# Which engine subtracts the low part of h1 in the first part of a fused graph-layer and expert kernel

## The chip, the cores and the metric

The kernel runs on one core of one Trainium2 chip. The metric is the device time of one execution in microseconds, as the median of several runs.

## The reference, cut to what matters

x is (128, 128, 256), adj is (128, 128). A layer normalisation of x goes through a gated graph layer, and its result is added to x (call it x1). A second layer normalisation gives x2, which goes through eight experts of three linear layers. The experts are mixed by one softmax over the mean of x2, and the mix is added to x1.

```python
x1 = x + relu(msg_in + msg_out + msg_loop)          # of layernorm(x)
x2 = layernorm(x1)
w  = softmax(mean(x2, axis=0) @ Wr + br)
h1 = relu(bn(einsum('bfd,edh->bfeh', x2, W1) + b1)) # layer 1
h2 = relu(bn(einsum('bfeh,ehk->bfek', h1, W2) + b2))# layer 2
y  = einsum('bfeh,ehd->bfed', h2, Wo) + bo          # layer 3
out = x1 + einsum('bfed,fe->bfd', y, w)
```

Matrix products of the experts are made of three terms, w_hi*hi + w_lo*hi + w_hi*lo, in which hi is a value cast to float32r and lo is the value less its cast. So each activation needs a cast and a subtraction before the next layer.

## The kernel before, in words

**Tiles and units.** The batch is cut into 32 tiles of four rows (R = 512 columns, two chunks of 128 partitions). A unit u is one tile with one expert: u = 8 t + e. In the first part the softmax weights are not known yet, as they need the mean over all tiles. So the first part makes x1 and x2 of all 32 tiles and takes 120 units (15 tiles) through layers 1 and 2, whose result z2 is spilled to DRAM. The second part takes the other 17 tiles through all three layers and does layer 3 of the spilled ones.

**Slots and steps.** The first part is written as slots s = 0 to 31 (`slots`, `slot(k, j)` with s = 4 k + j), each with four steps i = 0 to 3. Every engine has its own program of the same slots. From s = 2 on a slot also takes four units, u0 to u0 + 3, one in each step. TensorE (PE) does in a step: layer 1 of unit u0 + i (12 matmuls); in steps 0 and 1 the messages of tile s (half p = i); in steps 0 and 1 of odd slots four transposes of x2; then layer 2 of the unit two steps back. In what follows u0' is the first unit of the next slot.

**What ScalarE (ACT) does.** `relu1` (line 585) evicts layer 1 in two halves to z1 or z1_odd. `gate_in` (L625) evicts the messages to t_ring. `x_hi` (L614) and `norm1` (L636) follow in some steps, `relu2` (L585 too) evicts layer 2. In step 3 `norm2` (L645) makes x2 of tile s in t_ring, as soon as POOL has its rstd and shift, and `sigmoid` (L654) the gates of the next tile. ACT works in order, so relu1 of u0' stands behind norm2.

**What VectorE (DVE) does.** In each step `split1_hi` (L851) casts z1 into h1h; it waits for both halves of relu1 and, as h1h has two buffers, for layer 2 of the unit two before. Behind the cast, by steps: step 0: `add_out` (L818), then the statistics of tile s + 2 (L783); step 1: `mean_var` (L794), `add_out`, in odd slots `x_lo` (L843), then `add_loop` (L827) and `make_x1` (L834); step 2: in odd slots `x_lo`, then the statistics of x1 (L783), six `gate_logits` (L808), `mean_var` of x1 (L794); step 3: six more `gate_logits`.

**What GpSimd (POOL) does.** In each step `split1_lo` (L487) subtracts: h1l = z1 - h1h. In step 0 `sum_x2` (L500) adds x2 of the tile before into acc, behind the wait for norm2 (`s_x2`). In step 1 `rsqrt` (L468 to L476) for x, in step 3 `rsqrt` for x1, which waits for mean_var of step 2. In step 2 of the slots with j = 1, `weight_lo` (L481) subtracts the low part of one block of weights.

**Who waits for whom around the change.** PE's layer 1 of a unit waits for relu1 of the unit before (`s_z1`, half by half). PE's messages of half 1 wait for gate_in and add_out of half 0 (`s_t1`, `s_t2`). PE's layer 2 waits for h1h and, before its third term, for h1l (`s_h1l`). relu1 waits for h1l of two units before, as z1 is reused. In the second part DVE already does cast and subtraction one behind the other (L851, L856).

Of the kernel before, what the change touches and what calls it, by code (L numbers as in the profile page):

```python
# [5 lines left out]
ALU = mybir.AluOpType  # L6
ACT = mybir.ActivationFunctionType
AX_X = mybir.AxisListType.X
F32 = mybir.dt.float32
# [7 lines left out]
def adj_ffn_kernel(  # L17
# [54 lines left out]
    with ExitStack() as ctx:  # L72
        def sb(name, shape, dt=F32):
            return ctx.enter_context(nc.sbuf_tensor(name, shape, dt))

        def sem(name):
            return ctx.enter_context(nc.semaphore(name))
# [27 lines left out]
        z1 = sb("z1", [P, HW])  # L105
        h1h = sb("h1h", [P, 2, HW], F32R)
        h1l = sb("h1l", [P, 2, HW], F32R)
# [20 lines left out]
        with ExitStack() as side_a:  # L128
            def sba(name, shape, dt=F32):
                return side_a.enter_context(nc.sbuf_tensor(name, shape, dt))  # L130
# [5 lines left out]
            z1_odd = sba("z1_odd", [P, HW])  # L136
# [85 lines left out]
        s_h1h = sem("h1_hi_ready")  # L222
        s_h1l = sem("h1_lo_ready")
# [27 lines left out]
        def some(n, top=None):  # L251

            return not isinstance(n, int) or (0 <= n and (top is None or n < top))
# [22 lines left out]
        def first_unit(k, j):  # L276

            return k * (RING * 4) + (j * 4 - LAG * 4)
# [9 lines left out]
        def w_cols(e):  # L288
            return slice(e * WCOLS, (e + 1) * WCOLS)
# [160 lines left out]
        @block.gpsimd  # L450
        def _(pool):
            nc.gpsimd.memset(ident[:], 0.0).then_inc(s_ident0, 1)
            nc.gpsimd.memset(ones[:], 1.0).then_inc(s_fill, 1)
            nc.gpsimd.memset(neg_half[:], -0.5).then_inc(s_fill, 1)
            nc.gpsimd.memset(neg_one[:], -1.0).then_inc(s_fill, 1)
            nc.gpsimd.memset(gate_b[:], 0.0).then_inc(s_fill, 1)
            pool.wait_ge(s_ident0, 1)
            nc.gpsimd.affine_select(out=ident[:], in_=ident[:], compare_op=ALU.not_equal, fill=1.0, base=0,
                                    pattern=[[-1, P]], channel_multiplier=1).then_inc(s_ident, 1)
            nc.gpsimd.memset(acc[:], 0.0).then_inc(s_acc, 1)  # L460
            pool.wait_ge(s_fill, 4)

            def rsqrt(which, i, mv, rstd, shift):

                pool.wait_ge(s_mv[which], i + 1)
                if some(i - 1):
                    pool.wait_ge(s_rs[which], i)
                nc.gpsimd.tensor_tensor(neg_mu[:, which], mv[:, :, 0], neg_one[:],  # L468
                                        ALU.mult).then_inc(s_step[which], 1)
                nc.gpsimd.tensor_scalar(var_eps[:, which], mv[:, :, 1], LN_EPS, None,  # L470
                                        ALU.add).then_inc(s_step[which], 1)
                pool.wait_ge(s_step[which], i * 3 + 2)
                nc.gpsimd.tensor_tensor(rstd, var_eps[:, which], neg_half[:, 0:Q],
                                        ALU.pow).then_inc(s_step[which], 1)
                pool.wait_ge(s_step[which], i * 3 + 3)
                nc.gpsimd.tensor_tensor(shift, neg_mu[:, which], rstd, ALU.mult).then_inc(s_rs[which], 1)  # L476

            def weight_lo(m, layer, cols, slot):

                pool.wait_ge(s_whi, m + 1)  # L480
                nc.gpsimd.tensor_tensor(w_lo[:, layer, cols], w_raw[:, slot, :],  # L481
                                        w_hi[:, layer, cols].bitcast(F32), ALU.subtract).then_inc(s_wlo, 1)

            def split1_lo(u, par, z):

                pool.wait_ge(s_h1h, u + 1)
                nc.gpsimd.tensor_tensor(h1l[:, par], z[:], h1h[:, par].bitcast(F32),  # L487
                                        ALU.subtract).then_inc(s_h1l, 1)

            def bn_rsqrt():  # L490
                pool.wait_ge(s_bnvar, 1)
                nc.gpsimd.tensor_tensor(bn_rstd[:].rearrange("p l c -> p (l c)"),
                                        bn_var[:].rearrange("p l c -> p (l c)"), neg_half[:],
                                        ALU.pow).then_inc(s_bnrstd, 1)

            def sum_x2(s, j):

                pool.wait_ge(s_x2, s + 1)
                pool.wait_ge(s_acc, s + 1)
                nc.gpsimd.tensor_tensor(acc[:], acc[:], t_ring[:, j % 2].rearrange("p q d -> p (q d)"),  # L500
                                        ALU.add).then_inc(s_acc, 1)

            def slot(k, j):
                s = k * RING + j
                u0 = first_unit(k, j)
                head = isinstance(s, int) and s < LAG
                for i in range(4):
                    if i == 3 and some(s):
                        if some(s - 2):

                            pool.wait_ge(s_x2, s - 1)
                        rsqrt(1, s, mv2[:, j % 2], rstd2[:, j % 2], shift2[:, j % 2])
                    if some(u0 + i):
                        split1_lo(u0 + i, i % 2, (z1, z1_odd)[i % 2])
                    if i == 1 and some(s + 2, NQ):
                        if some(s):

                            pool.wait_ge(s_h, s + 1)
                        rsqrt(0, s + 2, mv1[:, j % 2], rstd1[:, j % 2], shift1[:, j % 2])
                    if i == 0 and some(s - 1):  # L520
                        sum_x2(s - 1, j - 1)
                    if head and s >= -1:
                        m = 4 * (s + 1) + i
                        weight_lo(m, m % 2, w_cols(m // 2), m % WRING)
                    if isinstance(s, int) and s == LAG:
                        m = 12 + i
                        weight_lo(m, m % 2, w_cols(m // 2), m % WRING)
                    if head and s == 0 and i == 1:
                        bn_rsqrt()
                    if i == 2 and j == 1 and some(k - 1):  # L530
                        weight_lo(k + (NW - 1), 2, bass.ds((k - 1) * WCOLS, WCOLS), 0)
                    if i == 3 and j == 3 and isinstance(k, int) and k == NQ // RING - 1:
                        weight_lo(k + NW, 2, bass.ds(k * WCOLS, WCOLS), 0)

            slots(pool, slot)

            def residual(dst, done, loaded, n):

                pool.wait_ge(loaded, n)
                nc.gpsimd.tensor_tensor(dst[:], dst[:], bo_mix[:, None, :].to_broadcast([P, Q, D]),  # L540
                                        ALU.add).then_inc(done, 1)

            def tile(f, t, par, d):
                first = isinstance(f, int) and f == 0
                for e in range(E):
                    if first and e == 0:
                        sum_x2(NQ - 1, NQ - 1)
                    if e == 5:
                        if first:
                            pool.wait_ge(s_bo, 1)  # L550

                        residual(x1_in[par], s_res, s_x1in[par],
                                 f * 8 + (16 - 8 * (1 - par)))
                    if e == 7 and d is not None:
                        residual(x1_def, s_resd, s_x1d, d * 16 + 16)

            full_tiles(pool, tile)
# [179 lines left out]
        def _(dve):  # L737
# [108 lines left out]
            def split1_hi(u, par, z):  # L846

                dve.wait_ge(s_z1, u * KC + KC)
                if some(u - 2):
                    dve.wait_ge(s_l2, u * KC - KC)  # L850
                nc.vector.tensor_copy(h1h[:, par], z[:]).then_inc(s_h1h, 1)  # L851

            def split1_lo(u, par):

                dve.wait_ge(s_h1h, u + 1)
                nc.vector.tensor_tensor(h1l[:, par], z1[:], h1h[:, par].bitcast(F32),  # L856
                                        ALU.subtract).then_inc(s_h1l, 1)

            def slot(k, j):
                s = k * RING + j  # L860
                u0 = first_unit(k, j)
                tn = tile_of(k, j) + 1
                for i in range(4):
                    if i == 1 and some(s + 2, NQ):
                        stats_done(0, s + 2)
                    if some(u0 + i):
                        split1_hi(u0 + i, i % 2, (z1, z1_odd)[i % 2])
                    if i == 1 and some(s + 2, NQ):
                        mean_var(0, mv1[:, j % 2])
                    if i < 2 and some(s):  # L870
# [73 lines left out]
            def tile(f, t, par, d):  # L944
                first = isinstance(f, int) and f == 0
                for e in range(E):
                    u = t * E + e
# [10 lines left out]
                        nc.vector.tensor_reduce(neg_max[:], bank[:, 6, 0:E], AX_X, ALU.max,  # L958
                                                negate=True).then_inc(s_soft, 1)
                    split1_hi(u, e % 2, z1)  # L960
                    split1_lo(u, e % 2)
                    if first and e == 0:
                        dve.wait_ge(s_featT, 1)
                        nc.vector.tensor_scalar(featT[:], bank[:, 5, 0:D], 1.0 / B, None,
# [297 lines left out]
```

## Time and profile before

| | |
|---|---|
| median of 3 runs | 2410.81 us (2410.43 to 2413.39) |
| the profiled execution | 2412.44 us, of which the span of its trace is 2410.6 us |
| PE busy over the span | 98% |
| DVE, ACT, POOL busy | 72%, 43%, 27% |
| granted TensorE clock, mean | 0.99 |

The span runs from the first to the last instruction of the core. Engines work side by side, so busy shares do not add up; what counts for the time is the engine that is never without work, and what it waits for when it is.

### The profile page before, as it was taken

To read this page: it belongs to the slowest core of one execution; us is meant where nothing else is said; L and a number is where in the kernel's file an instruction comes from. 1 tells how busy PE (TensorE), PEld (TensorE's weight loads), DVE (VectorE), ACT (ScalarE), POOL (GpSimd) and SP (SyncE) were. 2 spreads that over 40 slices of the span, in tenths; PEclk is the share of its full clock that TensorE was granted. 3 is DMA by queue.
4 is the path that set the end of the run, shared out by engine and by line. 5 is a ranking of instruction groups with operands and counts; after the bars stand their busy time and mean duration, and the time that the engine had idled before them with its cause. 6 is when DMAs were issued, how large, how long until landed. Compare 5 with 4: busy or idle time off the path is not lost.

```text
span 2410.6 us, 31769 instructions
## 1 busy us (share of the span) xinstructions
PE 2353.6 (98%) x10329; PEld 1892.5 (79%) x10329; DVE 1735.4 (72%) x2878; ACT 1042.7 (43%) x1567; POOL 656.3 (27%) x476
## 2 busy tenths in 40 slices
PE   4899999999999999999999999999999999999998
PEld 2677777777777777888888888888888888888887
DVE  5666566666656655688878878878878878878876
ACT  2566666666666664433233233233233332332332
POOL 4666666666666651000000000000001000000000
PEclk7999999999999999999999999999999999999999
DMA  4343333343433332012222222222222222222221
GB/s 132 118 153 140 144 148 139 136 152 148 153 143 137 133 131 88 9 53 86 72 70 88 70 74 84 70 75 84 70 77 81 70 79 80 70 79 79 70 70 44
DMA packets 95489, 235.31 MB, mean 98 GB/s; under 512 B 8154, under 2 KB 48258, under 8 KB 95362
## 3 DMA queue, kind: packets, MB, share of 16 engines
q1 hardware_dynamic: 94066, 232.98, 27.4%
q8 instruction: 77, 1.26, 0.2%
q10 hardware_dynamic: 1296, 0.66, 0.1%
q14 instruction: 50, 0.41, 0.1%
HBM read 120.36 MB, written 113.25 MB: 97 GB/s over the span
## 4 chain that ended last, share of the span: by engine, by line
PE 94%; DMA 1%; ACT 1%; issue 0%; SPq 0%; DVE 0%; DVEq 0%; ACTq 0%
PE bank L1053 29%; PE bank L1055 29%; PE bank L1060 29%; PE bank L1042 4%; DMA x_in<-x_scratch 1%; PE bank L1029 1%; PE bank L1138 1%; PE bank L1045 1%; PE bank L1043 1%; ACT z L585 0%; SPq L316 0%; ACT t_ring L645 0%; PE bank L1162 0%; PE bank L1180 0%; DVE x_in L930 0%
## 5 line engine op out<-in xcount | busy, mean ns | idle before, releaser
L585 ACT ACTIVATE z<-bank,bn_shift,bn_scale 128x512 f32<-128x512 f32 x904 | 698.8, 779 | 1022.2 <-PE bank L1060 1022.1
L1053 PE MATMUL bank<-h1h,w_hi 128*128 128x512 f32 x1024 | 411.1, 402 | 1.5 <-ACT z L585 1.5
L851 DVE CAST h1h<-z 128x1024 fp32r<-128x1024 f32 x196 | 135.8, 693 | 383.4 <-PE bank L1060 379.8
L1053 PE MATMUL bank<-xh,w_hi 128*128 128x512 f32 x1024 | 400.2, 391 | 6.5 <-ACT z L585 4.7
L1055 PE MATMUL bank<-h1h,w_lo 128*128 128x512 f32 x1024 | 400.5, 391 | 0.0
L1055 PE MATMUL bank<-xh,w_lo 128*128 128x512 f32 x1024 | 399.4, 390 | 0.0
L1060 PE MATMUL bank<-xl,w_hi 128*128 128x512 f32 x1024 | 317.5, 391 | 5.3 <-DVE xl L843 5.3
L1060 PE MATMUL bank<-h1l,w_hi 128*128 128x512 f32 x1024 | 315.6, 389 | 0.0
L540 POOL TENSOR_TENSOR x_def<-x_def,bo_mix 128x1024 f32<-128x1024 f32 x15 | 41.1, 2742 | 816.8 <-DMA x_def<-x_scratch 816.8
L1053 PEld LDWEIGHTS bank<-xh,w_hi 128*128 128x128 f32 x1024 | 192.7, 188 | 49.1 <-issue 5.6
L1060 PEld LDWEIGHTS bank<-xl,w_hi 128*128 128x128 f32 x1024 | 192.9, 189 | 45.9 <-DVE xl L843 5.7
L1060 PEld LDWEIGHTS bank<-h1l,w_hi 128*128 128x128 f32 x1024 | 192.2, 188 | 42.2
L1055 PEld LDWEIGHTS bank<-xh,w_lo 128*128 128x128 f32 x1024 | 192.8, 188 | 39.8
L1053 PEld LDWEIGHTS bank<-h1h,w_hi 128*128 128x128 f32 x1024 | 192.6, 188 | 38.9 <-ACT z L585 1.9
L1055 PEld LDWEIGHTS bank<-h1h,w_lo 128*128 128x128 f32 x1024 | 192.7, 188 | 36.7
L1053 PE MATMUL bank<-h2h,w_hi 128*128 128x512 f32 x544 | 211.8, 389 | 0.9 <-DVE h2h L910 0.9
L1055 PE MATMUL bank<-h2h,w_lo 128*128 128x512 f32 x544 | 211.6, 389 | 0.0
L540 POOL TENSOR_TENSOR x_in<-x_in,bo_mix 128x1024 f32<-128x1024 f32 x17 | 51.5, 3029 | 546.6 <-DMA x_in<-x_scratch 516.4
L808 DVE CUSTOM_DVE_ANT_0 prod<-h_ring,gate_w,gate_b 128x256 f32<-128x256 f32 x384 | 186.9, 544 | 5.7 <-DVE bn L783 5.4
L1053 PE MATMUL bank<-h2dh,w_hi 128*128 128x512 f32 x480 | 186.7, 389 | 0.0
L1055 PE MATMUL bank<-h2dh,w_lo 128*128 128x512 f32 x480 | 186.7, 389 | 0.0
L912 DVE TENSOR_TENSOR h2l<-z,h2h 128x1024 fp32r<-128x1024 f32 x136 | 181.3, 1333 | 4.6
(113 smaller groups left out, 3713.6 us busy)
## 6 DMA issues: line engine op xcount, KB each, us to landing
z_scratch<-z SPq DMA_DIRECT2D x120, 512.0 KB, 2.7
z2d<-z_scratch SPq DMA_DIRECT2D x120, 512.0 KB, 3.3
x_in<-x_scratch SPq DMA_DIRECT2D x49, 512.0 KB, 4.2
x_ring<-in_x_dram SPq DMA_DIRECT2D x32, 512.0 KB, 4.3
x_scratch<-x_ring SPq DMA_DIRECT2D x32, 512.0 KB, 3.4
x_scratch<-t_ring SPq DMA_DIRECT2D x32, 512.0 KB, 2.9
out_dram<-x_in SPq DMA_DIRECT2D x17, 512.0 KB, 6.1
x_def<-x_scratch SPq DMA_DIRECT2D x15, 512.0 KB, 5.5
```

Source lines behind the costliest of these rows:

```text
L540: nc.gpsimd.tensor_tensor(dst[:], dst[:], bo_mix[:, None, :].to_broadcast([P, Q, D]), ALU.add).then_inc(done, 1)
L585: return nc.scalar.activation(z, bank[:, b, :], ACT.Relu, bias=bn_shift[:, layer, i:i + 1], scale=bn_scale[:, layer, i:i + 1])
L808: ins = nc.vector.tensor_tensor_reduce(out=prod[:, n % 2], in0=h_ring[:, j % 2, q, :], in1=gate_w[:, g, :], scale=1.0, scalar=gate_b[:, g: ...
L851: nc.vector.tensor_copy(h1h[:, par], z[:]).then_inc(s_h1h, 1)
L912: nc.vector.tensor_tensor(h2l[:], z2[:, e % 2, :], h2h[:].bitcast(F32), ALU.subtract).then_inc(s_h2l, 1)
L1029: ins = nc.tensor.transpose(bank[:, b, q * N:(q + 1) * N], x2_in[:, q, c * P:(c + 1) * P], ident[:])
L1042: nc.tensor.matmul(dst, matT[:], moving, start=True, stop=False)
L1043: nc.tensor.matmul(dst, ident_r[:], edge_hi[:, i:i + 1, :].to_broadcast([P, 2, D]), start=False, stop=False)
L1045: ins = nc.tensor.matmul(dst, ident_r[:], edge_lo[:, i:i + 1, :].to_broadcast([P, 2, D]), start=False, stop=True)
L1053: nc.tensor.matmul(dst, w_at(w_hi, n, e, c, h), hi[:, rows], start=(first and c == 0), stop=False)
L1055: nc.tensor.matmul(dst, w_at(w_lo, n, e, c, h), hi[:, rows], start=False, stop=False)
L1060: ins = nc.tensor.matmul(dst, w_at(w_hi, n, e, c, h), lo[:, rows], start=False, stop=(last and c == KC - 1))
```

## The change

POOL's `split1_lo` is removed, with its call in POOL's slots. DVE's `split1_lo`, which was used in the second part alone, takes the buffer z as an argument and is called in DVE's slots too, right behind `split1_hi`. It waits for the cast (`s_h1h`) and then subtracts. Nothing else changes.

```diff
-            def split1_lo(u, par, z):
-
-                pool.wait_ge(s_h1h, u + 1)
-                nc.gpsimd.tensor_tensor(h1l[:, par], z[:], h1h[:, par].bitcast(F32),
-                                        ALU.subtract).then_inc(s_h1l, 1)
-
@@ POOL, slot
-                    if some(u0 + i):
-                        split1_lo(u0 + i, i % 2, (z1, z1_odd)[i % 2])
@@ DVE
-            def split1_lo(u, par):
+            def split1_lo(u, par, z):
 
                 dve.wait_ge(s_h1h, u + 1)
-                nc.vector.tensor_tensor(h1l[:, par], z1[:], h1h[:, par].bitcast(F32),
+                nc.vector.tensor_tensor(h1l[:, par], z[:], h1h[:, par].bitcast(F32),
                                         ALU.subtract).then_inc(s_h1l, 1)
@@ DVE, slot
                         split1_hi(u0 + i, i % 2, (z1, z1_odd)[i % 2])
+                        split1_lo(u0 + i, i % 2, (z1, z1_odd)[i % 2])
@@ DVE, tile of the second part
-                    split1_lo(u, e % 2)
+                    split1_lo(u, e % 2, z1)
```

## Rows read from the trace of the kernel before

**Rows 1.** Chain that ended last, whole span: shares by engine

```profile
PE 94%; DMA 1%; ACT 1%; issue 0%; SPq 0%; DVE 0%; DVEq 0%; ACTq 0%
```

**Rows 2.** Windows, first part: us, busy PE, PEld, DVE, ACT, POOL, clock, DMA share, GB/s

```profile
100.00:900.00 800.00, 797.44 (x3347) 616.47 (x3346) 499.40 (x1538) 522.24 (x872) 501.59 (x377) 1.00 0.38 143
```

**Rows 3.** Groups of instructions by form: POOL in 200:800, DVE in 1000:2300; busy, mean ns | idle before

```profile
L487 POOL TENSOR_TENSOR h1l<-z,h1h 128x1024 fp32r<-128x1024 f32 x43 | 103.2, 2400 | 78.5 <-DVE h1h L851 78.5
...
L856 DVE TENSOR_TENSOR h1l<-z,h1h 128x1024 fp32r<-128x1024 f32 x117 | 143.5, 1226 | 4.0
```

**Rows 4.** Timeline of slot 19 (odd, j = 3), DVE: start us, us, instruction [idle before]

```profile
558.75 0.69 DVE L851 CAST h1h<-z_odd 128x1024 fp32r<-128x1024 f32 x1 [5.79 <-PE bank L1060]
...
561.01 2.40 DVE L827 SCALAR_TENSOR_TENSOR t_ring<-h_ring,gates,t_ring 128x256 f32<-128x256 f32 x4
563.44 1.23 DVE L834 SCALAR_TENSOR_TENSOR x_ring<-t_ring,x_ring 128x1024 f32<-128x1024 f32 x1
564.59 0.68 DVE L851 CAST h1h<-z 128x1024 fp32r<-128x1024 f32 x1
565.20 0.68 DVE L843 TENSOR_TENSOR xl<-bank,xh 128x512 fp32r<-128x512 f32 x1
567.36 0.68 DVE L808 CUSTOM_DVE_ANT_0 prod<-h_ring,gate_w,gate_b 128x256 f32<-128x256 f32 x1 [0.18 <-DVE bn L783]
...
570.00 0.37 DVE L794 BATCH_NORM_AGGREGATE mv<-bn 128x2 f32<-128x6 f32 x4
570.29 0.65 DVE L851 CAST h1h<-z_odd 128x1024 fp32r<-128x1024 f32 x1
570.87 0.47 DVE L808 CUSTOM_DVE_ANT_0 prod<-h_ring,gate_w,gate_b 128x256 f32<-128x256 f32 x1
...
577.74 0.69 DVE L851 CAST h1h<-z 128x1024 fp32r<-128x1024 f32 x1 [4.36 <-PE bank L1060]
578.35 0.87 DVE L818 SCALAR_TENSOR_TENSOR t_ring<-bank,gates,t_ring 128x256 f32<-128x256 f32 x2
```

**Rows 5.** The same slot, POOL

```profile
559.52 2.41 POOL L487 TENSOR_TENSOR h1l<-z_odd,h1h 128x1024 fp32r<-128x1024 f32 x1 [3.86 <-DVE h1h L851]
...
570.97 0.46 POOL L470 TENSOR_SCALAR var_eps<-mv 128x4 f32<-128x4 f32 x1
...
580.87 2.37 POOL L500 TENSOR_TENSOR acc<-acc,t_ring 128x1024 f32<-128x1024 f32 x1
```

**Rows 6.** The same slot, ACT: norm2, then relu1 of u0'

```profile
573.06 2.08 ACT L645 ACTIVATE t_ring<-x_ring,shift,rstd 128x256 f32<-128x256 f32 x4 [2.65 <-POOL shift L476]
...
575.15 1.43 ACT L585 ACTIVATE z<-bank,bn_shift,bn_scale 128x512 f32<-128x512 f32 x2
```

**Rows 7.** The same slot, PE: first matmul of layer 1 of u1', then its messages

```profile
577.54 0.39 PE L1053 MATMUL bank<-xh,w_hi 128*128 128x512 f32 x1
...
580.26 1.02 PE L1042 MATMUL bank<-h_ring,in_matT 128*128 128x512 f32 x2
```

**Rows 8.** Timeline of DVE, slot 18 (even): cast of u1, cast of u0'

```profile
530.66 0.69 DVE L851 CAST h1h<-z_odd 128x1024 fp32r<-128x1024 f32 x1 [5.30 <-PE bank L1060]
...
550.17 0.69 DVE L851 CAST h1h<-z 128x1024 fp32r<-128x1024 f32 x1 [4.90 <-PE bank L1060]
```

**Rows 9.** Timeline of all engines, slot 2, just after the start of the units

```profile
78.59 1.43 ACT L585 ACTIVATE z<-bank,bn_shift,bn_scale 128x512 f32<-128x512 f32 x2
...
79.50 0.47 PE L1053 MATMUL bank<-xh,w_hi 128*128 128x512 f32 x1 [2.95 <-ACT z L585]
...
83.16 2.36 POOL L500 TENSOR_TENSOR acc<-acc,t_ring 128x1024 f32<-128x1024 f32 x1
...
84.75 1.33 DVE L851 CAST h1h<-z_odd 128x1024 fp32r<-128x1024 f32 x1 [1.79 <-ACT z_odd L585]
...
85.48 1.74 POOL L481 TENSOR_TENSOR w_lo<-w_raw,w_hi 128x512 fp32r<-128x512 f32 x1
```

**Rows 10.** Windows, the stretch after that wait of 2.95 us; columns as in Rows 2

```profile
81.00:84.00 3.00, 3.00 (x8) 2.34 (x7) 1.96 (x6) 2.07 (x5) 3.00 (x2) 0.50 0.64 197
```

## Prediction before the result
> **What bounds the kernel now.** I read the chain of waits first: TensorE holds 94% of it [rows 1]. Then the windows of the first part: in 800 us PE is idle for 2.56 us, at full clock, with DVE busy 62% and POOL 63% [rows 2]. So PE bounds the first part, and anything that PE does not wait for is free. By the averages DVE has room: 116 subtractions (29 slots of four) of 1.23 us are 143 us, and DVE idles for 301 us there. But a share of busy time does not say how late a single instruction may be, so I then read one slot on the timeline of each engine and looked for work that is hidden by little.
>
> Slot 19 (odd, j = 3), counted from its cast of u1 at 558.75 [rows 4]: PE starts layer 1 of u1', the second unit of the next slot, at 18.79 (577.54), and its messages 2.72 later (580.26) [rows 7]. Two things must be ready by then. First, relu1 of u0' (the first half ends 0.78 after 575.15, so at 17.18) must free the bank: **slack 1.6 us**. It stands behind norm2 [rows 6], norm2 behind POOL's rsqrt, and that behind mean_var, the last link of a chain that DVE works off without a pause from the cast of u1 to 570.37 [rows 4]. Second, add_out must end before the messages: it ends at 579.22, **slack 1.04 us**.
>
> **The change part by part.**
>
> *Removed: POOL's subtraction*, 2.40 us each, 120 times [rows 3]. No wait of PE ends on h1l, so this alone gives nothing. It gives back lock time, though: while POOL runs, some DVE instructions wait for its end. The four add_loops of slot 19 take 2.40 us, with POOL's h1l running until 0.92 after their start; by the gate_logits, which have the same shape (0.47 long, 0.40 apart), four free ones take 3 x 0.40 + 0.47 = 1.67, so 0.73 is waiting [rows 4, 5]. The first gate_logit is 0.21 longer than a free one (0.68 against 0.47) [rows 4].
>
> *Added: DVE's subtraction.* In the second part it takes 1.23 us, and 0.03 passes before it [rows 3]. The cast's follower now starts 0.61 after the cast (577.74 to 578.35); with the subtraction between, 0.69 + 0.03 + 1.23 - 0.08 = 1.87 after it. So each subtraction adds **1.26 us** to DVE's chain. It waits only for the cast in front of it, and what is queued behind it is the whole rest of the step.
>
> *The chain to norm2, odd slot, from the cast of u1.* add_loop starts at 2.26 + 1.26 = 3.52; without the lock it takes 1.70 to make_x1, 5.22; the cast of u2 follows 1.15 later, 6.37 (before 5.84). From there to the gate_logits were 2.77 [rows 4], now 4.03: 10.40. Six of them took 2.64, less 0.21: 12.83, and mean_var ends at **13.20, before 11.62**.
>
> *POOL's rsqrt.* From mean_var's end to norm2's start were 2.69. In between var_eps waits for the gate_logit that runs: it ends 0.09 after it [rows 4, 5]. Now the subtraction of u3 stands there, which ends 1.26 after the cast where the gate_logit ended 0.40 after it: 0.86 later. So norm2 starts at 13.20 + 2.69 + 0.86 = **16.75, before 14.31**. The other six gate_logits, and with them the sigmoid, end before norm2 does; that cost is nothing.
>
> *PE's first stall.* relu1 starts 2.09 after norm2 [rows 6], its first half takes 0.78, and PE restarted 0.14 after such a half (78.59 + 0.77 to 79.50) [rows 9]: 19.76 against 18.79, **0.97 us**.
>
> *PE's second stall.* POOL's acc used to wait behind two h1l; now it starts as norm2 ends, 16.75 + 2.08 + 0.07 = 18.90, and takes 2.37: until 21.27. Both halves of relu1 of u0' end at 16.75 + 2.09 + 1.43 = 20.27, and the cast comes right into acc. The trace has this case once: the cast at 84.75 takes 1.33 instead of 0.69 and ends 0.56 after acc [rows 9]. So the cast ends at 21.83, the subtraction at 23.09, add_out (0.87, started 0.08 before) at 23.88, and PE may go on at 24.02. Layer 1 ended at 19.76 + 2.72 = 22.48: **1.54 us**. Together 2.51.
>
> The Trainium skill (SBUF — State Buffer, Who interferes with whom) says that whichever of VectorE and GpSimd issues first holds the shared port pair for its whole instruction and the other is fully blocked. The blocked cast above ended 0.56 after acc where a full 0.69 would follow by that rule, so the trace agrees but for 0.13; by the rule the sum would be some 3.8 us higher (29 slots).
>
> *Slots with j = 1.* weight_lo can now start while the cast of u2 runs and gets the port as that ends: the 1.74 us one started under a cast and ended 1.14 after it [rows 9]. The subtraction then ends 1.08 after that (its own 1.23, less some 0.15 that ran already, as with the cast): 0.96 later than free. First stall 1.93, second unchanged: 3.47.
>
> *Even slots.* No x_lo, two times 0.60 (565.20 less the cast's 564.59) [rows 4], so mean_var ends at 12.00, norm2 starts at 15.55. The next slot has four transposes, so the next cast stands 19.51 later [rows 8] and PE's layer 1 0.20 before it, 19.31. relu1 is ready for it at 18.56: no first stall. acc runs from 17.70 to 20.07, the cast wants to start at 19.51, ends at 20.63; subtraction 21.89, add_out 22.68, PE 22.82 against 19.31 + 2.72 = 22.03: 0.79.
>
> *The rest.* Stores of x1 and x2 leave SP up to 3 us later, slots ahead of who reads them; nothing. norm1 and rsqrt of x start earlier than before. Last slot: its norm2 stands ahead of the first relu1 of the second part; I take 1.5 (an estimate: half of one slot's delay, between 0 and 3). The second part is unchanged.
>
> **Sum.** 7 odd slots with j = 3 x 2.51 = 17.6; 7 with j = 1 x 3.47 = 24.3; 15 even x 0.79 = 11.9; last 1.5: **55 us**. The stalls don't pile up: the next cast of u1 waits for PE's layer 2 again. The profiled execution took 2412.4, 1.6 above the median of 2410.8; on the median, 2466.
>
> **Bounds.** Below: if the cast gets the port ahead of acc, the second stall of odd slots is 0.70 and of even ones 0.36 (0.20 + 1.87 + 0.87 + 0.14 after PE's start, less 2.72): sum 36. If also rsqrt is not held up, the first stalls are 0.11 and 1.07: 24. Above: the clock. After the wait of 2.95 us the granted clock stood at 0.50 for 3 us, the lower of its two levels (1.2 and 2.4 GHz) [rows 9, 10]. In j = 1 slots 1.93 and 1.54 us of waiting lie 2.7 us apart; if the clock fell for 3 us there, that is 1.5 us a slot, 11 in 7 slots, 21 in all 14 odd ones: 76.
>
> **The rivals.**
>
> *Only the added length counts.* If ACT's chain keeps inside its slack and acc is out of the way, add_out alone is late by 0.36 in 29 slots: 10 us, 2421. For it: the lock time given back is up to 0.94 of each slot's 2.5. Against: the chain reaches norm2 2.4 later with 1.6 of slack.
>
> *No change.* The work is hidden as the averages suggest: 2411. Against: 1.04 us of slack in front of add_out, and 1.26 is added there without any waits.
>
> *Faster.* POOL is slow at this: 2.40 against 1.23 us [rows 3], cast and subtraction done 1.2 us sooner, no h1l lock. It decides if what the lock gives back exceeds 2.52 us in each slot, so that mean_var comes earlier; then PE's own idle time, 2.56 us in 800 [rows 2] and about as much at the end of the part, is all there is: 2405. In slot 19 the lock gives back 0.94, so it is far from that. The Trainium skill (GPSIMD Engine Reference, Engine selection) puts elementwise work of two inputs on VectorE, GpSimd being about twice as slow; the rows agree on the ratio (1.96), and by that rule the change should gain.
>
> *The clock falls as well:* 2477 to 2487. For it: the one wait of this kind in the trace was followed by the lower level. Against: each single wait is shorter than that one.
>
> **How the numbers follow.** Forecast as reckoned, with its lower bounds: 0.72; the clock falls as well: 0.12; only the added length: 0.07; no change: 0.05; faster: 0.04. Within 0.2%, about what a measurement of this kernel can tell from no change, is 4.8 us, so 10 us counts as slower. Slower 0.91, same 0.05, faster 0.04. The time is 2466. The range leaves out the last three: from 2435 (24 us) to 2487 (76 us). Its own width comes from the port and the clock.
>
> **What would show it.** Right: PE waits on ACT's relu1 in odd slots alone (about 1 us, 2 us where j = 1) and on add_out (L818) in all slots, 1.5 us in odd and 0.8 in even ones; norm2 starts some 16.7 after the cast of u1; acc starts as norm2 ends, and the cast of u0' ends 0.56 after acc; slots last about 30.1, 31.0 and 28.4 us instead of 27.6. Wrong: waits of PE on add_out without a longer cast (then 36 or 10 us), none on relu1, a clock of 0.50 behind the stalls, or waits on h1h, h1l, x_lo or loads, which this reckoning has at nothing.

## The result and the profile after

The changed kernel takes 2461.1 us (median of 4 runs, 2460.92 to 2461.96) against 2411.9 us: slower by 49 us, a ratio of 1.0205 (95% interval 1.0187 to 1.0222). Its profiled execution took 2460.97 us, with a span of 2459.0 us, 48.4 us more than the span before.

The windows of the first part show where it went, and the last row a stretch at its end (columns as in [rows 2]):

```profile
100.00:900.00 800.00, 764.61 (x3165) 579.82 (x3164) 581.94 (x1581) 491.75 (x828) 207.18 (x254) 1.00 0.37 136
...
955.00:958.50 3.50, 3.14 (x9) 2.56 (x10) 0.23 (x1) 1.94 (x4) 1.78 (x1) 0.57 0.00 0
```

In the first row PE is idle for 35 us of 800, where it was idle for 2.56 [rows 2]. DVE rose from 499 to 582 us and is still free for 218; POOL fell from 502 to 207. No engine is full, and PE waits all the same. The list of PE's waits in 100 to 960 us says on whom (us in total, times, the longest):

```profile
PE bank L1035 <- DVE t_ring L810: 23.9, 29, 1.4
PE bank L1046 <- ACT z L577: 14.4, 15, 2.9
```

These are the two waits that were near: messages on add_out (now line 810), once in each of 29 slots, and layer 1 on relu1 (line 577), in 14 odd slots; the fifteenth wait on relu1 is one of layer 2 at the end of the part. (A matmul's shown end overlaps the next by about 0.17 us, so a stall by starts is that much longer than the idle time here.)

Slot 19 again, first DVE, to be read beside [rows 4]:

```profile
585.30 0.69 DVE L843 CAST h1h<-z_odd 128x1024 fp32r<-128x1024 f32 x1 [4.97 <-PE bank L1053]
586.02 1.23 DVE L848 TENSOR_TENSOR h1l<-z_odd,h1h 128x1024 fp32r<-128x1024 f32 x1
...
588.82 1.66 DVE L819 SCALAR_TENSOR_TENSOR t_ring<-h_ring,gates,t_ring 128x256 f32<-128x256 f32 x4
...
591.65 0.69 DVE L843 CAST h1h<-z 128x1024 fp32r<-128x1024 f32 x1
592.38 1.23 DVE L848 TENSOR_TENSOR h1l<-z,h1h 128x1024 fp32r<-128x1024 f32 x1
...
595.68 0.48 DVE L800 CUSTOM_DVE_ANT_0 prod<-h_ring,gate_w,gate_b 128x256 f32<-128x256 f32 x1 [0.17 <-DVE bn L775]
...
598.13 0.37 DVE L786 BATCH_NORM_AGGREGATE mv<-bn 128x2 f32<-128x6 f32 x4
598.42 0.66 DVE L843 CAST h1h<-z_odd 128x1024 fp32r<-128x1024 f32 x1
599.11 1.25 DVE L848 TENSOR_TENSOR h1l<-z_odd,h1h 128x1024 fp32r<-128x1024 f32 x1
...
605.30 1.46 DVE L843 CAST h1h<-z 128x1024 fp32r<-128x1024 f32 x1 [2.50 <-ACT z L577]
606.79 1.23 DVE L848 TENSOR_TENSOR h1l<-z,h1h 128x1024 fp32r<-128x1024 f32 x1
607.93 0.87 DVE L810 SCALAR_TENSOR_TENSOR t_ring<-bank,gates,t_ring 128x256 f32<-128x256 f32 x2
```

The subtractions take 1.23 to 1.25 us each. add_loop fell from 2.40 to 1.66 us and the first gate_logit from 0.68 to 0.48: nothing of POOL is in their way any more. mean_var ends at 598.50, 13.20 after the cast of u1 (11.62 before). The cast at 605.30, that of u0', takes 1.46 us. POOL, beside [rows 5]:

```profile
599.10 0.23 POOL L470 TENSOR_SCALAR var_eps<-mv 128x4 f32<-128x4 f32 x1
599.41 1.85 POOL L473 TENSOR_TENSOR rstd<-var_eps,neg_half 128x4 f32<-128x4 f32 x1
...
603.82 2.39 POOL L494 TENSOR_TENSOR acc<-acc,t_ring 128x1024 f32<-128x1024 f32 x1 [2.19 <-ACT t_ring L637]
```

acc starts as norm2 ends, and the cast that came into it ends at 606.76, 0.55 after acc. In the rsqrt it is the power (L473), not var_eps, that the subtraction of u3 holds up: the power ends at 601.26, 0.90 after the subtraction's end at 600.36. ACT, beside [rows 6], then PE, beside [rows 7]:

```profile
601.67 2.08 ACT L637 ACTIVATE t_ring<-x_ring,shift,rstd 128x256 f32<-128x256 f32 x4 [4.71 <-POOL shift L476]
...
603.75 1.43 ACT L577 ACTIVATE z<-bank,bn_shift,bn_scale 128x512 f32<-128x512 f32 x2
```

```profile
604.56 0.50 PE L1046 MATMUL bank<-xh,w_hi 128*128 128x512 f32 x1 [0.32 <-ACT z L577]
605.14 0.39 PE L1046 MATMUL bank<-xh,w_hi 128*128 128x512 f32 x1
...
606.96 0.61 PE L1053 MATMUL bank<-xl,w_hi 128*128 128x512 f32 x2
608.95 1.10 PE L1035 MATMUL bank<-h_ring,in_matT 128*128 128x512 f32 x2 [1.37 <-DVE t_ring L810]
```

Layer 1 starts 19.26 after the cast of u1 instead of 18.79, and the messages, due 2 x 0.227 after 606.96, come 1.54 later. From the cast of u1 to that of the next slot (averages over slots 3 to 29, by the starts of the casts) it is 29.32 us in slots with j = 3 (27.09 before), 30.30 with j = 1 (27.09) and 28.89 in even ones (28.36).

### The profile page after: what moved, and what is told of

Its sections match the earlier page's. It is cut to its first block, busy times and chain, and to the rows that moved or that the text cites. A ratio compares the mean times of both kernels' runs of the same rounds, so it can differ in the third digit from the quotient of the medians.

```text
span 2459.0 us, 31769 instructions
## 1 busy us (share of the span) xinstructions
PE 2365.9 (96%) x10329; PEld 1888.9 (77%) x10329; DVE 1852.9 (75%) x2998; ACT 1039.6 (42%) x1567; POOL 357.5 (15%) x356
## 3 DMA queue, kind: packets, MB, share of 16 engines
q8 instruction: 77, 1.26, 0.2%
## 4 chain that ended last, share of the span: by engine, by line
PE 62%; issue 1%; ACT 0%; DVE 0%; DMA 0%; POOL 0%; SPq 0%; ACTq 0%; DVEq 0%
PE bank L1046 20%; PE bank L1048 20%; PE bank L1053 20%; PE bank L1131 1%; PE bank L1022 1%; DMA x_in<-x_scratch 0%; ACT z L577 0%; PE bank L1155 0%; PE bank L1035 0%; PE bank L1173 0%; DVE h1h L843 0%; POOL rstd L473 0%; DVE x_in L923 0%; ACT L681 0%; DVE h2l L905 0%
## 5 line engine op out<-in xcount | busy, mean ns | idle before, releaser
L843 DVE CAST h1h<-z 128x1024 fp32r<-128x1024 f32 x196 | 149.1, 761 | 338.1 <-PE bank L1053 299.7
L848 DVE TENSOR_TENSOR h1l<-z,h1h 128x1024 fp32r<-128x1024 f32 x196 | 247.4, 1262 | 6.7
L905 DVE TENSOR_TENSOR h2l<-z,h2h 128x1024 fp32r<-128x1024 f32 x136 | 172.9, 1271 | 4.6
L893 DVE TENSOR_TENSOR z<-z,w_bcast 128x1024 f32<-128x1024 f32 x136 | 172.3, 1267 | 0.0
L800 DVE CUSTOM_DVE_ANT_0 prod<-h_ring,gate_w,gate_b 128x256 f32<-128x256 f32 x384 | 164.6, 488 | 5.5 <-DVE bn L775 5.3
```

What stands on the lines that cost most here:

```text
L800: ins = nc.vector.tensor_tensor_reduce(out=prod[:, n % 2], in0=h_ring[:, j % 2, q, :], in1=gate_w[:, g, :], scale=1.0, scalar=gate_b[:, g: ...
L848: nc.vector.tensor_tensor(h1l[:, par], z[:], h1h[:, par].bitcast(F32), ALU.subtract).then_inc(s_h1l, 1)
L893: return nc.vector.tensor_tensor(z, z, w_bcast[:, e:e + 1, :].to_broadcast([P, KC * Q, N]), ALU.mult)
L905: nc.vector.tensor_tensor(h2l[:], z2[:, e % 2, :], h2h[:].bitcast(F32), ALU.subtract).then_inc(s_h2l, 1)
```

## The experiments

All start from the changed kernel and leave the computation as it is. The theory is the prediction's: two stalls of PE in an odd slot and one in an even slot, which come from places in DVE's order and not from DVE's load. Ratios are to the kernel before, which was measured again beside them: 2411.26 us for the first four, 2412.54 us for the last three.

**All four subtractions on DVE, in other places.**

```diff
                     if some(u0 + i):
                         split1_hi(u0 + i, i % 2, (z1, z1_odd)[i % 2])
-                        split1_lo(u0 + i, i % 2, (z1, z1_odd)[i % 2])
+                        if i == 1:
+                            split1_lo(u0 + i, i % 2, (z1, z1_odd)[i % 2])
...
                         add_out(s, j, i)
+                    if i == 0 and some(u0):
+                        split1_lo(u0, 0, z1)
...
                         gate_logits(s + 1, j + 1, i - 2)
+                    if i == 3 and some(u0 + i):
+                        split1_lo(u0 + 2, 0, z1)
+                        split1_lo(u0 + 3, 1, z1_odd)
```

> The changed kernel, with DVE doing all four subtractions of a slot still, but in other places: step 0 behind add_out, step 1 right behind its cast, those of steps 2 and 3 behind the gate_logits of step 3. Theory (place, not load): the chain to mean_var is longer by one subtraction only, about as much as the lock time that POOL's subtraction took before; no stalls of PE are left in the slots, 2411 us, within 4 of the kernel before. Rival (DVE's load): 2461 us, as DVE does the same work.

Measured: 2411.33 us (10 runs), ratio 0.9998 (0.9989 to 1.0008). The window of the first part and PE's waits:

```profile
100.00:900.00 800.00, 798.04 (x3349) 616.76 (x3349) 594.21 (x1646) 523.10 (x871) 207.91 (x259) 1.00 0.38 143
```

```profile
PE bank L1052 <- ACT z L577: 3.2, 3, 1.5
PE bank L1028 <- DMA x_in<-x_scratch: 1.4, 4, 0.7
```

DVE is busy for 594 us of 800, a little more than in the changed kernel, and PE is idle for 1.96. The three waits on relu1 stand behind the last slot, and the kernel before has the same three. The load is not the cause; the places are.

**The subtraction of step 0 behind add_out** (the `i == 0` lines of that diff alone; the others stay behind their casts).

> The changed kernel, with the subtraction of step 0 put behind add_out instead of right behind its cast; the same instructions on every engine. Theory (it is the place in DVE's order that costs: PE waits for add_out, which stands behind the subtraction): add_out comes 1.26 us sooner, so PE's wait for it falls from about 1.54 to 0.3 us in the 14 odd slots and from 0.65 to 0 in the 15 even ones; the wait for relu1 in odd slots stays. 14 x 1.26 + 15 x 0.65 = 27 us less than 2461: 2434 us. Rival (DVE simply has 120 subtractions too many, wherever they stand): no change, 2461 us.

Measured: 2435.87 us, ratio 1.0096 (1.0081 to 1.0112). Slots fell from 29.32 to 28.06 (j = 3), from 30.30 to 29.05 (j = 1) and from 28.89 to 28.39 (even): 1.26, 1.25 and 0.50. No wait on add_out is in PE's list; what stays is

```profile
PE bank L1049 <- ACT z L577: 16.2, 17, 2.9
```

**acc behind that subtraction.**

```diff
                     if i == 0 and some(s - 1):
+                        if some(u0):
+                            pool.wait_ge(s_h1l, u0 + 1)
                         sum_x2(s - 1, j - 1)
```

> The changed kernel, with one more wait: POOL adds x2 of the tile before into acc only after DVE's subtraction of step 0 has ended. Theory (POOL's acc, which now starts as norm2 ends, holds up the cast of u0' and so add_out): the cast takes 0.69 us again instead of about 1.6, PE's wait for add_out falls from 1.54 to 0.70 in odd slots and from 0.65 to about 0.3 in even ones, 14 x 0.84 + 15 x 0.35 = 17 us less than 2461: 2444 us. Rival (only the length of the subtraction ahead of add_out counts, acc is beside it): 2461 us. If acc now collides with something later, waits appear behind add_out and the time is above 2461.

Measured: 2448.43 us, ratio 1.0151 (1.0135 to 1.0166); the theory said 2444. The cast of u0' and acc, in a slot like the one above, and PE's waits:

```profile
599.37 0.69 DVE L845 CAST h1h<-z 128x1024 fp32r<-128x1024 f32 x1 [2.50 <-ACT z L579]
```

```profile
601.54 2.37 POOL L494 TENSOR_TENSOR acc<-acc,t_ring 128x1024 f32<-128x1024 f32 x1 [5.84 <-DVE h1l L850]
```

```profile
PE bank L1048 <- ACT z L579: 15.3, 16, 2.9
PE bank L1037 <- DVE t_ring L812: 11.6, 29, 0.6
```

The cast takes 0.69 us again and the wait for add_out halves, from 23.9 to 11.6 us; slots fell by 0.79 and 0.77 (odd) and 0.19 (even; the theory said 0.35, but acc ran into the cast behind only some of these, as is shown below). So some 13 us of the loss are acc running into the cast; what is left of the wait for add_out goes with the subtraction's place, as the experiment on step 0 shows.

**The subtraction of step 3 behind its gate_logits.**

```diff
-                        split1_lo(u0 + i, i % 2, (z1, z1_odd)[i % 2])
+                        if i != 3:
+                            split1_lo(u0 + i, i % 2, (z1, z1_odd)[i % 2])
...
                         gate_logits(s + 1, j + 1, i - 2)
+                    if i == 3 and some(u0 + i):
+                        split1_lo(u0 + i, 1, z1_odd)
```

> The changed kernel, with the subtraction of step 3 behind the six gate_logits of that step. Theory (it stands in the way of POOL's rsqrt, whose small instructions wait for its end, and so of norm2): from mean_var's end to norm2's start about 2.7 us as in the kernel before, against some 3.15 in the changed one; PE's wait for relu1 falls by 0.47 us in the 14 odd slots, the wait for add_out in even ones by some 0.3: 11 us less than 2461, 2450 us. Rival (the rsqrt is late only because mean_var is): 2461 us.

Measured: 2452.28 us, ratio 1.0168 (1.0154 to 1.0182). Slots fell by 0.47, 0.46 and 0.17. POOL's rsqrt has its old lengths back:

```profile
594.22 0.46 POOL L470 TENSOR_SCALAR var_eps<-mv 128x4 f32<-128x4 f32 x1
594.77 1.13 POOL L473 TENSOR_TENSOR rstd<-var_eps,neg_half 128x4 f32<-128x4 f32 x1
```

**The subtractions of steps 2 and 3 behind the gate_logits of step 3** (the last lines of the first diff; step 0 keeps its place ahead of add_out).

> The changed kernel, with the subtractions of steps 2 and 3 behind the gate_logits of step 3, and that of step 0 left right behind its cast (so ahead of add_out). Theory (two separate stalls of PE, one by the chain to norm2 and one by add_out): the wait for relu1 is gone, the wait for add_out stays, but shorter, as norm2 and so acc end sooner: about 0.4 to 0.6 us in each of 29 slots, 2411 + 12 to 18: 2423 to 2429 us. Rival (there is one stall, shared by both, that goes as a whole): 2411 us, or 2461 us.

Measured: 2430.28 us, ratio 1.0076 (1.0061 to 1.0091), 1 us above the range of the theory. Now relu1 is out of the list but for the three waits behind the last slot, and add_out is in it in all 29 slots:

```profile
PE bank L1039 <- DVE t_ring L810: 11.2, 29, 0.6
PE bank L1050 <- ACT z L577: 3.2, 3, 1.5
```

This and the experiment on step 0 are a pair: each of the two stalls goes without the other.

**weight_lo of the slots with j = 1 in step 3.**

```diff
-                    if i == 2 and j == 1 and some(k - 1):
+                    if i == 3 and j == 1 and some(k - 1):
```

> The changed kernel, with POOL's weight_lo in the 7 slots with j = 1 moved from step 2 to step 3, behind the rsqrt. Theory (in the changed kernel weight_lo gets between the cast and the subtraction of u2 and holds up the chain to norm2 by 0.96 us): these slots become like those with j = 3, PE's wait for relu1 there falls from 1.3 to 0.3 us; 7 x 0.96 = 7 us less than 2461: 2454 us. Rival (slots with j = 1 are longer for another reason): 2461 us.

Measured: 2454.92 us, ratio 1.0175 (1.0162 to 1.0189). These slots fell from 30.30 to 29.31, to the length of those with j = 3. In the changed kernel (slot 21, DVE and POOL) the subtraction of u2 shows why; it ends 1.08 after weight_lo, which ran from 650.49 to 651.78:

```profile
649.89 0.69 DVE L843 CAST h1h<-z 128x1024 fp32r<-128x1024 f32 x1
650.62 2.24 DVE L848 TENSOR_TENSOR h1l<-z,h1h 128x1024 fp32r<-128x1024 f32 x1
...
650.49 1.29 POOL L481 TENSOR_TENSOR w_lo<-w_raw,w_hi 128x512 f32 x1 [2.51 <-ACT w_hi L573]
```

**The subtraction of step 2 done twice.**

```diff
+                if twice is not None:
+                    nc.vector.tensor_tensor(h1l[:, par], z[:], h1h[:, par].bitcast(F32),
+                                            ALU.subtract).then_inc(s_twice, 1)
+                    dve.wait_ge(s_twice, twice)
                 nc.vector.tensor_tensor(h1l[:, par], z[:], h1h[:, par].bitcast(F32),
                                         ALU.subtract).then_inc(s_h1l, 1)
...
+                        split1_lo(u0 + i, i % 2, (z1, z1_odd)[i % 2],
+                                  (s - 1) if i == 2 else None)
```

> The changed kernel, with the subtraction of step 2 done twice, 1.26 us more in DVE's chain of each slot. Theory (the chain from the cast of u1 by mean_var, rsqrt and norm2 to relu1 sets when PE goes on): 1.26 us more in each of the 14 odd slots; in even ones the slack of about 0.8 us goes, relu1 is late by 0.4 us and add_out by 1.5, about 1.3 us more; 38 us more than 2461: 2499 us, at full granted clock. Rival on the clock (longer waits bring the lower level): up to 1.5 us more in each of the 7 longest slots, 2510 us, with a granted clock under 1.00 in the first part. Rival (DVE's load alone): 30 x 1.26 us beside PE's work, hidden: 2461 us.

Measured: 2498.54 us, ratio 1.0361 (1.0345 to 1.0377). Slots rose by 1.24 (j = 3), 1.32 (j = 1) and 1.09 (even): what is put into the chain comes out at PE. For the clock, the window of the first part and a stretch behind PE's wait for relu1 in a slot with j = 1:

```profile
100.00:900.00 800.00, 742.42 (x3041) 560.38 (x3040) 598.82 (x1555) 471.21 (x792) 197.86 (x246) 0.99 0.35 131
200.20:203.70 3.50, 3.50 (x10) 2.34 (x8) 3.46 (x5) 3.50 (x7) 0.83 (x1) 0.57 0.82 286
```

The lower of the two levels (0.50, 1.2 GHz; the stretch shown has a mean of 0.57) came in four of the seven slots with j = 1, each time behind a wait of 2.6 us. The other three had waits of 2.5 to 2.6 us and kept the higher level. It cost little: the four lasted 31.68 us on average, the three 31.54, and PE, slower in the four, did not wait for add_out there. So the rival on the clock is real and small here. In the changed kernel the granted clock stays at 1.00 from 100 to 900 us.

## Why the prediction was right, and where it was off

It said 2466 us, slower; measured 2461. The two stalls and the paths to them are shown by the runs. Of its sum of 55 us 49 came. Two of its terms had the wrong size, the rsqrt and the second stall of even slots, and two things were not in it: what a restart costs, and the clock at the end of the part.

- **The chain to mean_var** was as worked out in odd slots: 13.20 after the cast of u1, both forecast and measured in slot 19, with the lock time given back in add_loop and the first gate_logit. Each of the two engines holds up the other: POOL's acc a cast of DVE (1.46 us for 0.69), and DVE's subtraction a power of POOL (1.85 us for 1.13). The Trainium skill (SBUF — State Buffer, Who interferes with whom) has the later one of the two fully blocked; here the cast ended 0.55 after acc and the power 0.90 after the subtraction, each less than its whole length.
- **POOL's rsqrt** was mis-sized. It was to be 0.86 later, with var_eps waiting for the subtraction of u3. But var_eps came in between cast and subtraction (599.10, 0.23 us), and only the power was held up. From mean_var's end to norm2's start it is 3.17 against 2.69 before: 0.48 later. The experiment on step 3 gives back 0.46 to 0.47 in an odd slot.
- **The first stall** came out at 0.48 in slot 19 (604.56 against 604.08, when the matmul before would let it start) for 0.97 forecast: 0.38 of the difference is the rsqrt, 0.09 that PE restarted 0.05 and not 0.14 after relu1's half.
- **The second stall of odd slots** was forecast at 1.54 and is 1.54 in slot 19. Its two causes are told apart: acc, which holds up the cast, and the length of the subtraction. That it agrees to the last digit is partly luck: acc, cast and add_out all came 0.36 to 0.38 earlier than forecast, and so did the end of layer 1, which started 0.50 earlier but took 0.13 longer.
- **The second stall of even slots** was mis-sized too: the sum has acc running into the cast of u0' behind all 15 of them. The cast was forecast to take 1.12 us there. Behind six of the seven slots with j = 0 it took 0.87 to 1.04 us, behind the seventh and the eight with j = 2 no more than 0.71, as acc was out of the way. Slots 18 (j = 2) and 20 (j = 0) of the changed kernel:

```profile
576.26 0.71 DVE L843 CAST h1h<-z 128x1024 fp32r<-128x1024 f32 x1 [3.26 <-PE bank L1053]
...
634.19 1.04 DVE L843 CAST h1h<-z 128x1024 fp32r<-128x1024 f32 x1 [2.93 <-PE bank L1053]
```

In slot 18 acc ended 19.85 after the cast of u1 (20.07 forecast), and the cast of u0' started at 19.70 (19.51 forecast). The first goes back to the rsqrt, shorter by 0.38, less 0.14 by which mean_var was late; why PE and with it that cast came 0.19 later stays open.
- **Not in the sum:** a restart costs a little more than the wait. The first matmuls of the same form after it are 0.58 apart (604.56 to 605.14) instead of 0.45 (577.54 to 577.99 before); with the messages it is about 0.2 a slot.
- **By slots:** 2.23 measured for 2.51 (j = 3), 3.21 for 3.47 (j = 1), 0.53 for 0.79 (even, the mean of both kinds). weight_lo is 0.99 of j = 1, for 0.96 forecast, and the subtraction ends 1.08 after it, as forecast. The prediction's slots of 30.1, 31.0 and 28.4 us started from one length, 27.6; from the 27.09 and 28.36 of odd and even slots before they would be 29.6, 30.6 and 29.2. Its two lower sums, 36 and 24 us, leave out the 1.5 of the last slot.
- **The end of the part:** the sum has 1.5 us for it, called an estimate. PE's wait for relu1 there was 1.46 us and is 2.91:

```profile
908.21 0.50 PE L1053 MATMUL bank<-h1h,w_hi 128*128 128x512 f32 x1 [1.46 <-ACT z L585]
...
955.36 0.67 PE L1046 MATMUL bank<-h1h,w_hi 128*128 128x512 f32 x1 [2.91 <-ACT z L577]
```

So that term was right, but the clock falls behind the longer wait, 0.57 over 955 to 958.5; behind the shorter one it stayed at 1.00. (In the run on step 3 it also stayed up behind a wait of 2.9 us there.) By casts the last slot is 2.94 us longer than before. With 7 x 2.23, 7 x 3.21 and 14 x 0.53, and next to nothing in slot 2, this makes up the 48.4 us of the span.
- **The rivals.** "Only the added length" fails by the waits on relu1 and by the run with acc moved; "no change" and "faster" by the result. "The clock falls as well" fails for the slots, where it stayed at 1.00, and holds once, at the end of the part. "Faster" was right on the instruction (1.23 against 2.40 us [rows 3]) and not on the kernel as changed: the slower engine's 2.40 us were hidden, the faster one's 1.23 stood in a queue ahead of work that PE waits for. The rule of the Trainium skill (GPSIMD Engine Reference, Engine selection), VectorE for elementwise work of two inputs, holds for the instruction and not for the kernel as changed.

## What to carry to other kernels

Before work goes to an engine with idle time, ask what stands behind it in that engine's order, and how much slack the consumer of each of those has: here 1.0 and 1.6 us of slack decided, not 301 us of idle time. Placing three of a slot's four subtractions behind the urgent work of their steps brought the whole loss back. And taking work off an engine moves what it does next: POOL's acc, let loose earlier, ran into a cast that it had missed in every slot from 100 to 900 us.

## What the runs showed of the hardware that was not expected

A small POOL instruction whose turn comes as a cast ends was not held up by the DVE subtraction that waits for that same cast (var_eps took 0.23 us from 599.10, the subtraction 1.25 from 599.11). A power on 128x4 was held up only in part: it took 1.85 us instead of 1.13 and ended 0.90 after the subtraction. And where PE would have waited anyway, the lower clock level cost next to nothing: 0.14 us a slot on average in the run with a subtraction done twice, where the prediction's price was 1.5.
